# Maxima of one image as a copied operand row, with a new order of products

### Which function is being tuned?

```python
# x: (16, 14, 14, 192) f32; 12 heads of 16; T = 196 tokens per image
x = x + L0(group_norm(x))    # attention with low-rank additions to q and v
x = x + L1(group_norm(x))    # q, k, v through a 3x3 depthwise conv and layer norm first
# in both layers, per image and head:
attn = (q * scale) @ k.T + rel_h[:, :, :, :, None] + rel_w[:, :, :, None, :]
attn = softmax(attn, axis=-1)
out = attn @ v               # L1 adds q; then a projection with bias
```

### What does the change do?

Image 1's `scores` take every second query into each half, so that the two maxima of a partition belong to neighbouring queries. Two small transfers per pair of heads copy them into row 127 of `q_aug`, which meets a key row of ones, and image 1's transposed scores contain them without an addition. The row is set to zero between the layers by a transfer from an empty row. `ORDER` writes out the order of TensorE: `s` scores, `T` transposed scores, `b` addition of maxima, `V` values, `p` projection, `r` input sum. VectorE does all 24 maxima of a layer and then six inversions; ScalarE takes the values behind each odd pair. The weight transfers on the same queue stand behind the copies of layer 0.

```diff
--- before.py
+++ after.py
@@ -51,6 +51,7 @@
 REL_ROWS = H * HC
 NF = 2 * H - 1
 AUG = 128
+MAX_ROW, ZERO_ROW = AUG - 1, AUG - 9
 STRIDE = 8
 SPREAD_Q = (4, 5, 6)
 SPREAD_REL = (0, 1, 2, 3)
@@ -76,6 +77,12 @@
         ("aug", 1): 0, ("max", 1): 6}
 
 
+ORDER = ["""s0 s1 s2 T0 T1 s3 s4 b0 b1 s5 b2 s6 b3 s7 T2 s8 b4 s9 b5 s10 T3 s11 b6 b7 V0 s12 T4 s13 b8 s14 b9 s15 T5 s16 b10 s17 b11
+            s18 s19 s20 V1 s21 s22 s23 T6 T7 V2 T8 r0 T9 V3 T10 p0 T11 V4 p1 V5 r1""",
+         """s0 s1 s2 T0 T1 s3 s4 b0 b1 s5 b2 s6 b3 s7 T2 s8 b4 s9 b5 s10 T3 s11 b6 b7 s12 T4 s13 b8 s14 b9 s15 T5 s16 b10 s17 b11
+            s18 V0 s19 s20 s21 V1 s22 s23 T6 T7 V2 T8 p0 T9 V3 T10 p1 T11 V4 p2 V5"""]
+
+
 def attention_steps(layer):
 
 
@@ -84,27 +91,17 @@
 
-    heads = G * NH
-    steps = [("scores", 0, 0), ("scores", 0, 1), ("scoresT", 0, 0), ("scores", 0, 2)]
-    for n in range(G * PAIRS):
-        i, p = divmod(n, PAIRS)
-        for m in range(2):
-            steps += [("bias", i, 2 * p + m)]
-            if 2 * n + 3 + m < heads:
-                steps += [("scores", *divmod(2 * n + 3 + m, NH))]
-        if n < G * PAIRS - 1:
-            steps += [("scoresT", *divmod(n + 1, PAIRS))]
-        else:
-            steps += [("project", 0, 0), ("project", 0, 1)] if layer else [("sum", 0, 0), ("sum", 1, 0), ("project", 0, 0)]
-        if n >= 2 and n % 2 == 0:
-            steps += [("values", *divmod(n // 2 - 1, QUADS))]
-    steps += [("values", 1, 2)]
+    names = {"s": ("scores", NH), "T": ("scoresT", PAIRS), "b": ("bias", NH), "V": ("values", QUADS), "p": ("project", QUADS), "r": ("sum", 1)}
+    steps = []
+    for step in ORDER[layer].split():
+        product, per_image = names[step[0]]
+        steps += [(product, *divmod(int(step[1:]), per_image))]
     if layer == 0:
-        steps += [("project", 0, 1), ("project", 0, 2), ("project", 1, 0), ("mean", 0, 0), ("project", 1, 1), ("var", 0, 0),
+        steps += [("project", 0, 2), ("project", 1, 0), ("mean", 0, 0), ("project", 1, 1), ("var", 0, 0),
                   ("project", 1, 2), ("early", 0, 0), ("early", 1, 0), ("mean", 1, 0), ("early", 0, 1), ("var", 1, 0),
                   ("early", 1, 1), ("biases", 0, 0)]
     else:
-        steps += [("project", 0, 2)] + [("project", 1, q) for q in range(QUADS)]
+        steps += [("project", 1, q) for q in range(QUADS)]
     return steps
 
 
@@ -265,6 +262,8 @@
                                                             sem("ln_ready"))
         w_v_ready, v_ready, rstd_ready, ln_var_ready, eps_set, log_ready = sem("w_v_ready"), sem("v_ready"), sem("rstd_ready"), sem("ln_var_ready"), sem("eps_set"), sem("log_ready")
         dve_step, passed = sem("dve_step"), sem("passed")
+        max_loaded = [sem(f"max_loaded{p}") for p in range(PAIRS)]
+        max_rows_cleared = sem("max_rows_cleared")
 
         def tile_c(quad):
             return bank_c[:, 0, 0:T]
@@ -436,15 +435,27 @@
                 load_rel(0, 0, i)
                 load_rel(0, 1, i)
 
+            def load_max(layer, p):
+
+                for m in range(2):
+                    a_wait_done(sp, ("scores", layer, 1, 2 * p + m))
+                    sp.dma_start(q_aug[MAX_ROW:MAX_ROW + 1, p, 1, m].bitcast(F32),
+                                 neg_max[:, 1, 2 * p + m].bitcast(F32)).then_inc(max_loaded[p], 16)
+
             sp.wait_ge(aug_loaded[1], 16 * MOVES)
+            for p in range(PAIRS):
+                load_max(0, p)
             for dst, src in conv_loads:
                 sp.dma_start(dst, src).then_inc(conv_loaded, 16)
             for t in range(3):
                 rows = slice(t * HD, (t + 1) * HD)
                 sp.dma_start(conv_w[:, rows], a["conv_w"][:, rows]).then_inc(conv_w_loaded[t], 16)
+
+            b_wait_done(sp, ("scoresT", 0, G - 1, PAIRS - 1))
+            sp.dma_start(q_aug[MAX_ROW:MAX_ROW + 1, :, 1].bitcast(F32), q_aug[ZERO_ROW:ZERO_ROW + 1, :, 1].bitcast(F32)
+                         ).then_inc(max_rows_cleared, 16)
             sp.wait_ge(q_high_ready, 3)
             take_wait()
-            b_wait_done(sp, ("scoresT", 0, G - 1, PAIRS - 1))
             load_q_high(1, 0)
             load_q_low(1, 0)
             load_rel(1, 0, 0)
@@ -457,6 +468,8 @@
             load_k_high(1, 1)
             load_k_low(1, 1)
             load_rel(1, 1, 1)
+            for p in range(PAIRS):
+                load_max(1, p)
             for i in range(G):
                 for z in range(2):
                     y_wait(sp, i, z, False)
@@ -520,10 +533,12 @@
                 a_wait_free(pe, use)
                 if i == 1 and n == 0:
                     pe.wait_ge(aug_loaded[1], 16 * MOVES * (layer + 1))
+                    if layer:
+                        pe.wait_ge(max_rows_cleared, 16)
                 if i == 0 and n == 0 and layer:
                     pe.wait_ge(centred_ready, 6)
                 for z in range(2):
-                    ins = mm(tile_a(use)[0:HALF, z * T:(z + 1) * T], q_aug[:, n // 2, i, n % 2, z * HALF:(z + 1) * HALF],
+                    ins = mm(tile_a(use)[0:HALF, z * T:(z + 1) * T], q_aug[:, n // 2, i, n % 2, z:T:2] if i else q_aug[:, n // 2, i, n % 2, z * HALF:(z + 1) * HALF],
                              k_aug[:, n // 2, i, n % 2, :], start=True, stop=True)
                 ins.then_inc(a_full_of(use), 1)
 
@@ -532,10 +547,14 @@
 
                 use = ("scoresT", layer, i, p)
                 b_wait_free(pe, use)
+                if i:
+                    pe.wait_ge(max_loaded[p], 32 * (layer + 1))
                 for m in range(2):
                     for z in range(2):
-                        mm(tile_b(use)[0:HALF, m, z * T:(z + 1) * T], k_aug[:, p, i, m, z * HALF:(z + 1) * HALF],
-                           q_aug[:, p, i, m, :], start=(z == 0), stop=False, skip_group_check=True)
+                        ins = mm(tile_b(use)[0:HALF, m, z * T:(z + 1) * T], k_aug[:, p, i, m, z * HALF:(z + 1) * HALF],
+                                 q_aug[:, p, i, m, :], start=(z == 0), stop=(i == 1 and z == 1), skip_group_check=True)
+                if i:
+                    ins.then_inc(b_full_of(use), 1)
 
             def add_max(layer, i, n):
 
@@ -918,10 +937,8 @@
                     dve.wait_ge(sums_padded, 1)
                 for n in range(G * PAIRS):
                     maxima(layer, *divmod(n, PAIRS))
-                    if n >= 4 and n % 2 == 0:
-                        normalise(layer, *divmod(n // 2 - 2, QUADS))
-                normalise(layer, 1, 1)
-                normalise(layer, 1, 2)
+                for quad in range(G * QUADS):
+                    normalise(layer, *divmod(quad, QUADS))
                 if layer == 0:
                     for i in range(G):
                         statistics(1, i)
@@ -1095,7 +1112,7 @@
                     softmax(layer, *divmod(n, PAIRS))
                     if layer and n == 0:
                         ln_rstds(2)
-                    if n >= 2 and n % 2 == 0:
+                    if n >= 3 and n % 2:
                         take_attn(layer, *divmod(n // 2 - 1, QUADS))
                 take_attn(layer, G - 1, QUADS - 1)
                 if layer == 0:
@@ -1342,6 +1359,8 @@
         first = STRIDE * REL_FIRST + SPREAD_REL[n]
         key_rows[first:first + STRIDE * (H - 1) + 1:STRIDE] = one_hot
 
+    key_rows[MAX_ROW] = 1
+
     taps = np.stack([arr(f"L1_conv_w_pool_{n}").reshape(3, 3, HD) for n in "qkv"], 2).reshape(3, 3, TR)
     conv_block = np.zeros((3, W, W, TR), np.float32)
     for i, j, mw in np.ndindex(3, 3, W):
```

### Where does the old version spend its time?

One profiled execution on the slowest core, in us unless ns is written; L12 is line 12 of the kernel. 1 busy time (PEld: TensorE's weight loads), 2 busy tenths in 40 slices (PEclk: granted clock), 3 DMA queues, 4 the chain that ended last, 5 costly groups with the idle time before them and its releaser, 6 DMA issues.

```text
span 109.5 us, 2416 instructions; the slowest of 8 cores (107.8 to 109.5 us)
## 1 busy us (share of the span) xinstructions
PE 100.8 (92%) x936; PEld 85.3 (78%) x938; DVE 71.5 (65%) x193; ACT 55.9 (51%) x100; POOL 23.5 (21%) x34
## 2 busy tenths in 40 slices
PE   5998999969999999997999999999979979999980
PEld 2574499959898888776989997998969868888760
DVE  5878924678878998275250569088909685998480
ACT  7238485752675656223323066879634764657400
POOL 8990090000010222220000000305080720222200
PEclk9999999999999999999999999999999999999999
DMA  2797025658628988000000000053586510000003
GB/s 45 189 219 214 7 78 147 180 176 233 168 72 242 239 270 259 29 3 0 0 0 6 0 0 0 13 155 99 164 238 181 153 54 0 3 6 0 0 0 110
DMA packets 6950, 10.82 MB, mean 99 GB/s; under 512 B 843, under 2 KB 6109, under 8 KB 6940
## 3 DMA queue, kind: packets, MB, share of 16 engines
q1 hardware_dynamic: 6940, 10.68, 35.0%
HBM read 4.66 MB, written 0.30 MB: 45 GB/s over the span
## 4 chain that ended last, share of the span: by engine, by line
PE 61%; DVE 11%; ACT 7%; SPq 7%; issue 6%; DMA 4%; POOL 1%; DVEq 0%
PE bank_b L548 7%; SPq L398 7%; PE bank_c L569 7%; PE bank_b L537 6%; PE bank_b L512 5%; PE bank_b L475 4%; PE bank_a L526 4%; DMA q_aug<-rel 4%; PE bank_b L704 3%; PE bank_a L590 3%; PE bank_a L704 3%; PE bank_b L725 3%; ACT ln_sq L1154 2%; PE bank_c L526 2%; PE bank_a L580 2%
## 5 line engine op out<-in xcount | busy, mean ns | idle before, releaser
L1090 ACT ACTIVATE probs<-bank_b 98x784 f32<-98x784 f32 x24 | 19.8, 825 | 10.6 <-PE bank_b L548 10.6
L892 DVE TENSOR_REDUCE neg_max<-bank_a 98x2 fp32r<-98x392 f32 x32 | 16.9, 550 | 3.7 <-PE bank_a L526 3.6
L548 PE MATMUL bank_b<-ident_r,neg_max 98*98 98x196 f32 x96 | 17.5, 267 | 0.0
L1257 POOL TENSOR_TENSOR attn<-attn,sums 128x196 f32<-128x196 f32 x11 | 6.7, 606 | 41.2 <-DVE sums L910 41.2
L548 PEld LDWEIGHTS bank_b<-ident_r,neg_max 98*98 98x98 f32 x96 | 12.0, 164 | 3.5 <-issue 2.8
L537 PE MATMUL bank_b<-q_aug,k_aug 128*98 128x196 f32 x96 | 12.7, 255 | 0.0
L526 PE MATMUL bank_a<-k_aug,q_aug 128*98 128x196 f32 x64 | 11.0, 256 | 0.6 <-issue 0.6
L892 DVE TENSOR_REDUCE neg_max<-bank_c 98x2 fp32r<-98x392 f32 x16 | 8.8, 552 | 4.2 <-PE bank_c L526 4.1
L569 PE MATMUL bank_c<-probs,v_aug 128*32 128x196 f32 x192 | 10.5, 335 | 0.0
L537 PEld LDWEIGHTS bank_b<-q_aug,k_aug 128*98 128x98 f32 x96 | 10.5, 163 | 0.0
L512 PE MATMUL bank_b<-full,rel_w 128*84 128x56 f32 x112 | 10.0, 257 | 0.0
(11 more groups left out here) (130 smaller groups left out, 181.0 us busy)
## 6 DMA issues: line engine op xcount, KB each, us to landing
conv_w<-in_conv_w SPq DMA_DIRECT2D x3, 771.8 KB
q_aug<-rel SPq DMA_DIRECT2D x16, 128.6 KB
q_aug<-high SPq DMA_DIRECT2D x8, 147.0 KB
k_aug<-high SPq DMA_DIRECT2D x8, 147.0 KB
q_aug<-low SPq DMA_DIRECT2D x4, 147.0 KB
k_aug<-low SPq DMA_DIRECT2D x4, 147.0 KB
w_qkv<-in_w_qkv SPq DMA_DIRECT2D x1, 432.0 KB
w_o_all<-in_w_o SPq DMA_DIRECT2D x1, 384.0 KB
```

The source lines that it names most:

```text
L548: ins = mm(dst[:, :, z * HALF:(z + 1) * HALF], neg_max[:, i, n, z:z + 1].to_broadcast([HALF, HALF]), ident_r[:].unsqueeze(1).to_broadcast( ...
L892: v.tensor_reduce(neg_max[:, i, 2 * p + m], tile_a(use)[0:HALF, 0:2 * T].rearrange("p (z t) -> p z t", z=2), AX_X, ALU.max, negate=True).t ...
L1090: s.activation(probs[0:HALF, pair % PROBS].rearrange("p m z t -> p m (z t)"), tile_b(use)[0:HALF, :, 0:2 * T], ACT.Exp).then_inc(b_done_of ...
L1257: v.tensor_tensor(attn[:, i, q, 0:T], attn[:, i, q, 0:T], sums[:, q, 0:T], ALU.mult).then_inc(attn_ready, 1)
```

### What were the times without the change?

| | us |
|---|---|
| time, median of 3 (111.35 to 111.44) | 111.42 |
| profiled execution, its own time | 111.66 |
| its span, slowest core (all: 107.8 to 109.5) | 109.5 |
| TensorE busy | 100.8 (92%) |
| VectorE busy | 71.5 (65%) |
| ScalarE busy | 55.9 (51%) |
| GpSimd busy | 23.5 (21%) |

### Faster or slower?

The kernel now needs 2.0% more time.

The changed kernel takes 113.58 us (median of 4 runs, 112.97 to 114.19) against 111.38 us for the kernel before: ratio 1.0203, 95% interval 1.014 to 1.0267. The forecast was 109.7 us.

What follows compares the result with a forecast made beforehand. Each layer was taken as bound, from the landing of image 1's operands to ScalarE's last copy, nearly all by TensorE work; gains of 1.1 and 0.5 us, together about 1.7 us, gave 109.7 us, between 107.9 and 111.6 us.

Steps and rivals of the forecast that it cites:

- the sum: Layer 0: last scores 5.4 us behind 32.0, transposed scores 0.4, ScalarE 6.6, last value products 0.8: 45.2 instead of 46.33.
- the slowest feeder of the last transposed scores: Attention, image 1: VectorE's 12 maxima at about 0.5 us, 6.0 us, before the last scores are read.
- The rival that came nearest: 12 copies hold the DMA-issuing queue 0.84 us each, 10 us; 2 us more per layer, 112.5 us; slower in all 0.17.
- The saving on TensorE: Behind image 1's start, 12 maximum additions fewer per layer, 0.18 us each: 2.2 us per layer, 4.4 in all, upper bound.
- Layer 1: Same sum: 103.0 instead of 103.51, gain 0.5 us, with image 0's values late and first projection waiting for inversions.
- The inversions: VectorE, behind the maxima: about 1.1 us each, run beside ScalarE's six exponentials and cost little.
- The start of image 1 fixed by its operands: Both attention stages: first scores at 32.00 and 89.80 us follow operands' landing; the change cannot move them relative to their stage.
- The later weight loads: Weight loads now behind the maxima's copies end some microseconds before they are needed.
- the sum of 1.7 us: Whole kernel: gains of 1.1 us in layer 0 and 0.5 us in layer 1, together about 1.7 us.

### Why was the prediction wrong?

The main cause: all 12 copies of maxima of a layer are issued by one queue, and each holds it 0.80 us although it moves 784 bytes, 9.62 us in a row, while VectorE makes the 12 maxima in 6.2 us. The last transposed scores, hence the last exponentials, value products and projection, wait for the last copy in both layers. With every second copy issued by GpSimd and nothing else altered, the kernel's ratio to the one before was 0.9903 instead of 1.0203, about 3.4 us less; with no copies at all, and so no maximum subtracted for image 1, it was 0.995. The 0.9903 and the 1.0203 were not measured together, but each against runs of the kernel before that were made with it.

The measure used below is the stretch from image 1's first scores to ScalarE's last copy of values. In layer 0 it was 14.33 us before, 15.24 us with the change, and 13.44 us with the change but without its copies: there the queue costs 1.8 us and turns a gain of 0.9 us into a loss of 0.9 us. In layer 1 it was 13.71, 15.16 and 14.63 us: there the copies add 0.5 us, and 0.9 us come from the rest of the change.

The Trainium skill, page "DMA: Bandwidth & Descriptors", section "Rules for kernel authors", says that spreading DMAs over several issuing engines gives no bandwidth and only saves sequencer issue time. The runs agree on the issue time: the copies of a layer move 12 times 784 bytes and take 9.62 us to issue, and sharing their issue between two engines took 3% off the time. Of bandwidth they show nothing.

Point by point:

- **The step that failed: the copies left out of the sum.** The forecast counted TensorE's work, 12 maxima of 0.5 us and ScalarE's six exponentials, and took 6.0 us as the slowest feeder of the last transposed scores. The slowest was the queue, 9.62 us. A row of 0.84 us for a queue entry stood in the trace; it was used for a rival and not for the sum. Without the copies the stretch of layer 0 was 13.44 us, near the 13.2 us of the sum; with them it was 15.24 us.
- **The rival that came nearest.** It said that each copy holds the queue like a move of operands (0.84 us), that the last transposed scores then wait 2 us more per layer, and that the kernel ends at 112.5 us. The mechanism was right, and so was the size in layer 0 (0.80 us for a copy, 1.8 us for the layer). In layer 1 the copies cost 0.5 us and not 2. Its sum was off too: two waits of 2 us on top of the forecast of 109.7 us make 113.7 us, not 112.5. That 113.7 lies so close to the measured 113.58 us is luck, as layer 1 lost by the rest of the change much of what the rival gave to the copies.
- **The saving on TensorE.** Right in size: 48 of 96 addition matmuls went, 17.5 us busy to 8.4. It was rightly called an upper bound; with no copies the layer-0 stretch was 13.44 us against 14.33 us before, 0.9 of the 1.1 us forecast.
- **Layer 1.** Forecast 13.2 us, a gain of 0.5. The forecast named image 0's late value products and the first projection's wait, but its sum has no term for them. Even without any copy the stretch was 14.63 us against 13.71 before, a loss of 0.9. TensorE stood idle ahead of image 1's first scores (0.94 us on the profiled core with no copies, 1.37 us on core 4 of the changed kernel), since the new order has less left to do there before the operands land. Image 0's first value products (0.80 us) come only afterwards, inside the stretch, and the first projection waited another 0.57 us for a product of GpSimd whose inversion was late.
- **The inversions.** "They cost little" is wrong where they stand alone: VectorE's new order in the kernel before, all else untouched, cost 1.3 us (ratio 1.0114), and its stretch of layer 1 grew by 1.0 us on all cores. In the changed kernel with its one queue they were not what decided: with one inversion per layer, and layer 1's first value products, moved ahead, the ratio was 1.0205. With the copies on two queues the same two moves cost 0.9% (0.9993 against 0.9903). The trace shows image 1's first maximum at 91.05 us, behind scores of 89.72 us; the two moves were not run apart.
- **The start of image 1 fixed by its operands.** On core 4, from which it was read, it held: 32.16 and 89.91 us against 32.00 and 89.80. Layer 1 itself began later there (ScalarE's copy ahead of its attention at 82.08 instead of 81.01 us), so 1 us of layer 0's loss was absorbed. It does not hold for the chip. On the seven other cores of the kernel before, image 1's first scores of layer 1 came at 88.17 to 89.14 us without a wait for operands; in the changed kernel all eight came at 88.94 to 90.06 us after an idle time of 1.18 us or more. A start read on the slowest core was taken for a fixed one.
- **The later weight loads.** As forecast, they cost nothing that shows: they are issued from 42.91 us instead of 31.82, and no wait of TensorE for them appears.
- **What the sum of 1.7 us came to.** Its terms, 1.1 and 0.5 us, add to 1.6. With the copies on two queues the change gains 1% (1.1 us); with one queue it costs 2%. The measured slowdown (2.2 us) is above core 4's 1.6 us: a core's span grew by the 1.5 us that the stretch of layer 1 gained and by what its start moved, from nothing (core 6) to 1.04 and 1.43 us (cores 1 and 2). Core 0, with its lower clock and a start 1.74 us later, grew by 4.3 us. The median of the eight is 2.2 us.

### What carries over to other kernels?

A small transfer costs its issuing queue a whole issue, here 0.80 us for 784 bytes, so a row of dependent small transfers is a serial stage like any engine: multiply their number by the issue time read from the trace and put it beside the other feeders of the same stage before counting what they save. If that product is the largest, share the issues between queues. Two limits can lie over each other: in layer 1 of this kernel moving the late inversion ahead gained nothing while the queue stood behind it. An engine's work that seems to run beside the critical path can be postponed only when all its consumers, and what stands behind them in the consumers' order, are also later; here postponing the inversions cost 1.3 us in the old order of products. And look for a wait that was read on the slowest core on the other cores too, before a forecast takes it for fixed.

### What did the runs show of the hardware?

- A copy of 98 pairs of 4-byte words into one row held the common queue 0.80 us, from one issue to the next; one issued by GpSimd took 0.56 us of that engine (0.72 us for the first of layer 0). A move of 16 long rows held the queue about 0.60 us, one of 14 rows 0.80 to 0.84 us, the load of a single row of biases 0.30 us. From the end of the last issue to the first matmul behind it passed 1.43 us.
- On core 0 of the changed kernel the granted clock fell in layer 1, from TensorE's higher level (2.4 GHz) to its lower (1.2 GHz), after TensorE had been idle 1.73 us; the other seven cores, idle 1.18 to 1.37 us there, ran at the higher level from 91 to 95 us. Its window rows, 87 to 95 us and one in the middle (TensorE busy, weight loads, VectorE, ScalarE, GpSimd, granted clock, DMA):

```profile
87.00:91.00 4.00, 2.27 (x24) 2.12 (x23) 2.31 (x6) 1.65 (x2) 1.22 (x2) 0.97 0.26 72
91.00:95.00 4.00, 4.00 (x37) 3.65 (x36) 3.28 (x6) 0.00 (x0) 0.00 (x0) 0.60 0.06 1
...
92.00:93.00 1.00, 1.00 (x8) 1.00 (x8) 0.65 (x2) 0.00 (x0) 0.00 (x0) 0.50 0.06 1
```

  and core 4 in the same execution, after an idle time of 1.37 us:

```profile
87.00:91.00 4.00, 2.63 (x29) 2.48 (x28) 2.69 (x7) 1.88 (x3) 1.58 (x2) 1.00 0.29 82
91.00:95.00 4.00, 4.00 (x59) 3.18 (x57) 3.73 (x8) 1.23 (x3) 0.00 (x0) 1.00 0.06 1
```

  Core 0 did 37 matmuls where core 4 did 59, and its stretch to ScalarE's last copy was 16.14 us (89.91 to 106.05) against 15.16 us. If the idle time brought the clock down, it cost twice; that it did was not tested.
